# Batch-wise opening, scores sixteen steps ahead, special rows at stride 16, and a moved sum of exponentials in a two-layer attention kernel

## What was changed

The opening takes only batch 0 through projection, transposition and split; batches 1 and 2 are projected between steps of S. The mask product of batch 0 is made by DVE from PSUM, and memsets are shared out between DVE, ACT and POOL. AHEAD goes from 14 to 16. The special rows lie 16 partitions apart (31, 63, 95, 127 in layer 0, eight rows in layer 1), with one load for each pair of edges and one for the maximum. In each group SP issues two of the stack loads, then the spread of the sums, then the other six. ACT stores the maximum at step 1 and loads it at step 5 of a group (before: 3 and 6). `total` moves from step 2 to step 3, behind a PV set; the copy of the sums moves to step 4 and the inversion to step 7.

```diff
-AHEAD = 14
+AHEAD = 16
...
+        if m < B:
+            return (("q", "Q", 0, "hi"), ("q", "Q", 2, "hi"), ("k", "Q", 0, "hi"), ("k", "Q", 1, "hi"),
+                    ("q", "Q", 1, "lo"), ("k", "Q", 2, "lo"))
+        return (("q", "Q", 0, "hi"), ("q", "Q", 1, "lo"), ("q", "Q", 2, "hi"), ("k", "K", 0, "hi"),
+                ("k", "K", 1, "hi"), ("k", "K", 2, "lo"))
 
     def part_buffer(kind, m):
...
+                    tile, edges = (q_tile, q_edges) if i == 6 else (k_tile, k_edges)
+                    if m < B:
+                        dst, src, rows = tile[31:P:32, par, hs], edges[0][m], 4
+                    else:
+                        dst, src, rows = tile[15:P:16, par, hs], edges[1][m - B], 8
+                    sp.dma_start(dst.bitcast(F32), src.unsqueeze(1).broadcast_to([rows, 4, T])).then_inc(stack_loaded[half, par], 16)
+
+            def stack_half(m, half, first=0, last=8):
+                for i in range(first, last):
+                    stack_part(m, half, i)
...
-            sp.wait_ge(edges_set, 1)
-            for r in range(2):
-                sp.dma_start(q_edge_sb[0][:, r], mask).then_inc(keep_loaded, 16)
-            sp.dma_start(bias_col[:, 0:1], bias.unsqueeze(0).broadcast_to([B, 1])).then_inc(keep_loaded, 16)
             sp.dma_start(ident[:, :], ident_in).then_inc(ident_loaded, 16)
-            load_x(1)
             for k, w in (("q1", wq1_t), ("k1", wk1_t), ("v1", wv1_t)):
                 sp.dma_start(w_raw[k], w.rearrange("(c p) o -> p c o", p=P)).then_inc(w_loaded[k], 16)
-            sp.dma_start(w_o[:, :], wo0_t.rearrange("(c p) o -> p c o", p=P)).then_inc(wo_loaded, 16)
+            sp.wait_ge(edges_set, 2)
+            sp.wait_ge(keep_loaded, 48)
+            sp.wait_ge(mrow_step, 4)
+            sp.dma_start(q_edges[0], q_edge_sb[0]).then_inc(edges_stored, 16)
+            sp.dma_start(k_edges[0], k_edge_sb[0]).then_inc(edges_stored, 16)
+            load_x(1)
             sp.wait_ge(edges_set, 5)
-            sp.wait_ge(keep_loaded, 48)
-            for l in range(2):
-                sp.wait_ge(mrow_step, 4 + 4 * l)
-                sp.dma_start(q_edges[l], q_edge_sb[l]).then_inc(edges_stored, 16)
-                sp.dma_start(k_edges[l], k_edge_sb[l]).then_inc(edges_stored, 16)
-            sp.wait_ge(edges_stored, 64)
+            sp.wait_ge(mrow_step, 8)
+            for r in range(2):
+                sp.dma_start(q_edges[1][:, 4 * r:4 * r + 4], q_edge_sb[1]).then_inc(edges_stored, 16)
+                sp.dma_start(k_edges[1][:, 4 * r:4 * r + 4], k_edge_sb[1]).then_inc(edges_stored, 16)
             sp.wait_ge(tiles_set, 2)
-            stack_half(0, 0)
+            stack_half(0, 0, 0, 6)
+            sp.wait_ge(edges_stored, 96)
+            stack_half(0, 0, 6, 8)
             load_mask(1)
             stack_half(0, 1)
             load_x(2)
+            sp.dma_start(w_o[:, :], wo0_t.rearrange("(c p) o -> p c o", p=P)).then_inc(wo_loaded, 16)
+            load_mask(2)
...
+                    stack = None
                     if m < B:
                         if g == 0:
-                            stack_half(m + 1, 1)
+                            stack = (m + 1, 1)
+                        elif m < B - 1:
+                            stack = (m + 2, 0)
+                    elif g < 2 and m + 1 < M:
+                        stack = (m + 1, g)
+                    if stack:
+                        stack_half(*stack, 0, 2)
+                    if gg >= 1:
+                        spread_sums(gg - 1)
+                    if stack:
+                        stack_half(*stack, 2, 8)
...
-            pool.memset(q_edge_sb[0], 0.0).then_inc(edges_set, 1)
-            pool.memset(q_tile[:].bitcast(F32), 0.0).then_inc(tiles_set, 1)
+            pool.memset(zero[:, :], 0.0).then_inc(zero_set, 1)
...
             split_x(0)
...
-            for m in range(3):
+            low_q0(0, 0)
+            low_q0(1, 0)
+            split_x(1)
+            for m in range(1, 3):
                 mask_q(0, m)
                 mask_q(1, m)
                 low_q0(0, m)
                 low_q0(1, m)
                 split_x(m + 1)
-            pool.memset(v1[:, :], 1.0).then_inc(v_set, 1)
...
+                        if m == 4 and s == 6:
+                            pool.memset(v1[:, :], 1.0).then_inc(v_set, 1)
...
-                    dst = q_tile[123:P:4, par, 4 * g:4 * g + 4].bitcast(F32)
-                    act.dma_start(dst.rearrange("a s (q b c) -> a (s q) b c", b=4, c=32),
-                                  max_rows[gg].rearrange("(b hl jq) c -> hl jq b c", b=4, hl=2)).then_inc(max_loaded, 16)
+                    dst = q_tile[63:P:64, par, 4 * g:4 * g + 4]
+                    src = max_rows[gg].rearrange("(b hl jq) c -> hl jq b c", b=4, hl=2)
                 else:
-                    src = max_rows[gg].rearrange("(b ab hl pq) c -> ab hl pq b c", b=4, hl=2, ab=2)
-                    for ab in range(2):
-                        dst = q_tile[64 * ab + 59:64 * ab + 64:4, par, 2 * g:2 * g + 2].bitcast(F32)
-                        act.dma_start(dst.rearrange("a s (q b c) -> a (s q) b c", b=4, c=32), src[ab]).then_inc(max_loaded, 16)
+                    dst = q_tile[31:P:32, par, 2 * g:2 * g + 2]
+                    src = max_rows[gg].rearrange("(b ah pq) c -> ah pq b c", b=4, ah=4)
+                act.dma_start(dst.bitcast(F32).rearrange("a s (q b c) -> a (s q) b c", b=4, c=32), src).then_inc(max_loaded, 16)
...
-            for m in range(3):
-                for half in range(2):
-                    read_unit("Q", half, m)
-                for half in range(2):
-                    high_q0(half, m)
-                if m < 2:
-                    for half in range(2):
-                        read_unit("V", half, m)
-
+            for r in (0, 2):
+                act.dma_start(q_edge_sb[0][:, r], mask).then_inc(keep_loaded, 16)
+            act.dma_start(bias_col[:, 0:1], bias.unsqueeze(0).broadcast_to([B, 1])).then_inc(keep_loaded, 16)
+            act.wait_ge(zero_set, 1)
+            for tile, par, done in ((q_tile, 0, tiles_set), (k_tile, 1, tiles_odd_set)):
+                act.activation(tile[:, par].rearrange("p s t -> p (s t)"), zero[:, :].broadcast_to([P, SLOTS * T]), ACT.Copy).then_inc(done, 1)
+            for half in range(2):
+                high_q0(half, 0)
+                read_unit("Q", half, 0)
+            for half in range(2):
+                read_unit("V", half, 0)
+            act.activation(q_tile[:, 1].rearrange("p s t -> p (s t)"), zero[:, :].broadcast_to([P, SLOTS * T]), ACT.Copy).then_inc(tiles_odd_set, 1)
+            for half in range(2):
+                read_unit("Q", half, 1)
+            for half in range(2):
+                high_q0(half, 1)
+            for half in range(2):
+                read_unit("V", half, 1)
...
             load_max(0)
+            for half in range(2):
+                read_unit("Q", half, 2)
+            for half in range(2):
+                high_q0(half, 2)
+            act.wait_ge(edges_stored, 96)
...
                     exponent(t)
-                    if s % 8 == 6 and gg + 1 < 6 * B:
+                    if s % 8 == 1 and gg + 1 < 6 * B:
+                        store_max(gg + 1)
+                    if s % 8 == 5 and gg + 1 < 6 * B:
                         load_max(gg + 1)
                     if s % 8 == 2 and gg > 0:
                         read_context(gg - 1)
-                    if s % 8 == 3 and 0 < gg <= 2 * B:
+                    if s % 8 == 4 and 0 < gg <= 2 * B:
                         read_sums(gg - 1)
                     for kind, half, n in units_read_at(m, s):
...
-                    if s % 8 == 3 and gg + 1 < 6 * B:
-                        store_max(gg + 1)
...
+            def mask_q0(half):
+                dve.wait_ge(mask_loaded, 16)
+                dve.wait_ge(proj_full["Q"], half + 1)
+                dve.tensor_tensor(raw_k[:, half], misc[:, :], mask_b[:, :], ALU.mult).then_inc(masked, 1)
...
-            dve.memset(k_tile[:].bitcast(F32), 0.0).then_inc(tiles_set, 1)
+            dve.memset(k_tile[:, 0].bitcast(F32), 0.0).then_inc(tiles_set, 1)
+            dve.wait_ge(keep_loaded, 48)
+            mask_rows(0)
             split_w(0, "q0")
-            dve.wait_ge(keep_loaded, 48)
...
+            mask_rows(1)
+            mask_q0(0)
+            split_w(1, "q1")
+            mask_q0(1)
+            split_w(2, "k1")
+            split_w(3, "v1")
...
-                    if s % 8 == 6 and gg > 0:
+                    if s % 8 == 7 and gg > 0:
                         invert(gg - 1)
...
-            for m in range(3):
-                for half in range(2):
-                    unit("Q", half, m, 0, 1)
-                if m < 2:
-                    for half in range(2):
-                        unit("V", half, m, 0, 1)
+            for half in range(2):
+                unit("Q", half, 0, 0, 1)
+            for half in range(2):
+                unit("V", half, 0, 0, 1)
```

(95 more changed lines are left out.)

## What the kernel has to compute

```python
q = xt @ Wq.T                                # layer 0: 8 heads of 32; q is also key and value
scores = scale * einsum('bhqd,bhkd->bhqk', qh, qh)
logits = (scores * cmask + (1.0 - cmask) * NEG) * rmask
attn = softmax(logits, axis=-1)
ctx = einsum('bhqk,bhkd->bhqd', attn, qh)
x = x + transpose(ctx @ Wo.T)
...
Q, K, V = proj(Wq), proj(Wk), proj(Wv)       # layer 1: 16 heads of 16, on the new x
att = einsum('bhqd,bhkd->bhqk', Q, K) / 4 + b
att = softmax(att * m + (1.0 - m) * NEG_INF, axis=-1)
x = x + transpose(einsum('bhqk,bhkd->bhqd', att, V))
```

## Where the time went without the edit

| | |
|---|---|
| time, median of 3 | 1565.21 us (1565.0 to 1573.47) |
| the profiled execution: its own time | 1566.32 us |
| the profiled execution: span | 1564.5 us |
| granted TensorE clock, mean | 0.976 of full speed |
| busy: PE, DVE, ACT, POOL | 1397.0, 1137.0, 956.5, 751.5 us |

### One profiled run, no edit

How to read it: one execution, slowest core, us unless ns; L and a number is a source line. 1 busy time by engine, 2 the same in 40 slices (tenths; PEclk the granted TensorE clock), 3 DMA queues, 4 the chain that set the end, 5 groups by cost and what they waited for, 6 DMA issues and landing times.

```text
span 1564.5 us, 22690 instructions
## 1 busy us (share of the span) xinstructions
PE 1397.0 (89%) x7872; PEld 609.8 (39%) x7872; DVE 1137.0 (73%) x1265; ACT 956.5 (61%) x1089; POOL 751.5 (48%) x524
## 2 busy tenths in 40 slices
PE   3799999999999999989989989988999899899874
PEld 2454444444444445433333333333333333333321
DVE  5687767777777777768777777767887777777781
ACT  2265556555555554546667667666776667677664
POOL 7555555555666564524344434534443543445212
PEclk9999999999999999989999999999999999999898
DMA  6334445555554544343443344344334433433402
GB/s 188 126 115 147 148 148 159 156 156 161 163 151 150 148 147 122 114 131 94 130 118 108 115 132 129 96 125 132 109 116 145 130 103 123 127 96 101 138 25 70
DMA packets 157298, 199.03 MB, mean 127 GB/s; under 512 B 62496, under 2 KB 63904, under 8 KB 157120
## 3 DMA queue, kind: packets, MB, share of 16 engines
q1 hardware_dynamic: 130752, 194.43, 40.6%
q10 hardware_dynamic: 26432, 3.15, 1.4%
HBM read 76.42 MB, written 19.66 MB: 61 GB/s over the span
## 4 chain that ended last, share of the span: by engine, by line
PE 56%; DMA 15%; DVE 9%; ACT 7%; issue 5%; SPq 4%; POOL 1%; ACTq 0%; POOLq 0%; DVEq 0%
PE ctx_bank L809 16%; PE pair L793 16%; PE misc L753 11%; PE pair L776 10%; DMA q_tile<-max_rows 8%; ACT probs L554 6%; DVE row_max L639 4%; DMA resid<-in_x 4%; DVE acc_y L659 4%; SPq L256 2%; PE misc L820 1%; DMA inv_rows<-inv_flat 1%; PE misc L822 1%; ACT v L524 1%; DMA inv_sum<-inv_rows 1%
## 5 line engine op out<-in xcount | busy, mean ns | idle before, releaser
L639 DVE TENSOR_REDUCE row_max<-pair 128x2 f32<-128x1024 f32 x768 | 928.0, 1217 | 272.6 <-PE pair L776 269.1
L554 ACT ACTIVATE probs<-pair 128x1024 f32<-128x1024 f32 x768 | 783.2, 1026 | 540.2 <-PE pair L793 513.5
L793 PE MATMUL pair<-q_tile,k_tile 64*128 64x512 f32 (+1 forms) x1536 | 444.3, 480 | 53.1 <-DMA q_tile<-max_rows 34.8
L776 PE MATMUL pair<-k_tile,q_tile 64*128 64x512 f32 (+1 forms) x1536 | 380.5, 414 | 52.6 <-ACT probs L554 47.4
L809 PE MATMUL ctx_bank<-probs,v 128*32 128x512 f32 x3072 | 416.1, 614 | 4.9 <-ACT ctx_sb L563 3.1
L793 PEld LDWEIGHTS pair<-q_tile,k_tile 64*128 64x128 f32 (+1 forms) x1536 | 179.0, 188 | 492.3 <-issue 293.8
L442 POOL TENSOR_TENSOR ctx_sb<-ctx_sb,inv_sum 128x512 f32<-128x512 f32 x64 | 81.9, 1280 | 422.0 <-DMA inv_sum<-inv_rows 414.7
L776 PEld LDWEIGHTS pair<-k_tile,q_tile 64*128 64x128 f32 (+1 forms) x1536 | 195.4, 191 | 117.4 <-ACT probs L554 80.7
L431 POOL TENSOR_TENSOR acc_y<-probs 128x1024 f32<-128x1024 f32 x64 | 151.2, 2385 | 13.1 <-ACT probs L554 11.4
L440 POOL TENSOR_TENSOR context<-ctx_sb,inv_sum 128x512 f32<-128x512 f32 x32 | 41.1, 1285 | 215.8 <-issue 107.3
L809 PEld LDWEIGHTS ctx_bank<-probs,v 128*32 128x32 f32 x3072 | 61.4, 108 | 138.6 <-issue 131.9
(11 more groups left out here) (64 smaller groups left out, 1036.7 us busy)
## 6 DMA issues: line engine op xcount, KB each, us to landing
q_tile<-hi_q SPq DMA_DIRECT2D x96, 256.0 KB
k_tile<-hi_k SPq DMA_DIRECT2D x96, 256.0 KB
inv_sum<-inv_rows SPq DMA_DIRECT2D x96, 256.0 KB
q_tile<-lo_q SPq DMA_DIRECT2D x48, 256.0 KB
k_tile<-lo_k SPq DMA_DIRECT2D x48, 256.0 KB
x_tile<-in_x SPq DMA_DIRECT2D x16, 512.0 KB, 5.4
mask_b<-in_mask SPq DMA_DIRECT2D x32, 256.0 KB, 5.9
k_tile<-hi_q SPq DMA_DIRECT2D x32, 256.0 KB
```

The source lines that it names most:

```text
L554: act.activation(probs[:, t % RING], pair[t_tenancy(t) % 3][:, :], ACT.Exp, scale=SCALE[layer(m)]).then_inc(exp_done, 1)
L639: dve.tensor_reduce(dst, pair[s_tenancy(t) % 3][:, :], AX.X, ALU.max).then_inc(reduce_done, 1)
L776: done = pe.matmul(bank[:, j], q_tile[rows, par, slot, c * P:(c + 1) * P], k_tile[rows, par, slot], start=True, stop=True)
L793: done = pe.matmul(bank[:, j], k_tile[rows, par, slot, c * P:(c + 1) * P], q_tile[rows, par, slot], start=True, stop=True)
```

## Measured

Slower: a run takes 7.5% more time than it did.

The changed kernel takes 1686.95 us (median of four runs, 1683.27 to 1687.93) against 1569.34 us before: the ratio is 1.0745 (95% interval 1.0701 to 1.0789), slower by 7.5%. The profiled execution took 1683.27 us by its own time, with a span of 1681.5 us and a mean granted clock of 0.952 (before: 0.976).

What follows compares the result with a forecast made beforehand. The prediction took the kernel as bound by TensorE (PE), busy 1397.0 of 1564.5 us. Its terms summed as 1565.2 - 13 - 28 - 3 + 15 = 1536; it predicted 1538 us, range 1512 to 1568.

Steps and rivals of the forecast that it cites:

- The opening: Start of the kernel: first scores near 32 us, first transposed scores at about 54 instead of 66.87; gain about 13 us.
- Cost: Layer 0 stack halves, six loads now behind the spread: slack gone, half a microsecond in each of 30 groups, 15 us lost.
- The ones-matmuls: Ones-matmuls placed beside a PV set: may bring 3 us.
- Maximum rows: PE's 34.8 us of waits after the opening: each load gets about one step more, 28 us gained.
- Scores sixteen ahead: In layer 0 a stack half is wanted eight steps after it could be loaded, before ten; the slack is gone.
- The strongest way to slower: Every stack half lands 2.3 us late, 69 us over 30 groups, time about 1590 us; slower given 0.12.

## Looking back

### Why the prediction was wrong

I forecast 1538 us, faster by over 1% with a chance of 0.67; measured were 1687 us, slower by 7.5%. The main cause is two small moves in the order of work, which together cost 188 us: with the residual load put back ahead of the spread of the sums, and the ones-matmuls, the copy of the sums and the inversion put back one step, and the rest of the change kept, the kernel took 1498.6 us in place of 1687.0.

- **The opening** was forecast to give 13 us, by first transposed scores near 54 us. They came at 46.7 and gave 20 us. The mechanism was right and its size too small.
- **The step that failed first: "Cost", the term of 15 us for stack loads behind the spread.** SP now issues six of the eight stack loads of a half behind the spread of the sums, which waits for ACT's copy. I saw that, followed those loads, and asked only whether they come in time for the scores. They do: PE waited 0.7 us in all for the edge rows that end a stack half, where I had counted 15 us. I did not go on to what stands behind them in the same queue. In layer 0 that is the residual load, which the old order issued ahead of the spread; SP's waits for the copy there grew from 25.6 to 187.2 us. The residual load came about 4 us too late in 15 batches, and PE waited 61.3 us for the addition, since the addition must free the one PSUM bank that the next projection writes. With that load alone moved ahead again the wait was 0.5 us and the kernel took 1624.6 us, 62 us less.
- **The ones-matmuls "may bring 3 us".** This step had the wrong sign. In layer 0 the next projection that takes the bank `misc` stands at step 4 of a group, and ACT's copy out of it moved from step 3 to that same step. With the inversion alone back at its old step PE still waited 35.5 us in 31 places for the copy, and with all three back it no longer did. From 1617.8 to 1567.2 us, the ones-matmuls and the copy, which were moved together, cost 51 us.
- **Maximum rows: 28 us gained.** I held that sixteen steps ahead, an earlier store and one load where two stood give each load about one step more, and that the waits shrink by that much. The lead did grow: in layer 1 a load went out 4.9 us ahead of its group's first exponential, where it had been 2.8 us. But I took the load's own time as fixed. Where PE waited, the rows came 7.3 us after the issue in place of 2.5 (medians), 8.4 in place of 4.2 at the latest, and PE waited 40 us for them in place of 35. With SP's old order and the old three steps put back, and everything kept that was to bring these 28 us, PE still waited 38.8 us. The waits shrank to between 5 and 7 us only in runs that had both the six stack loads behind the spread and the inversion at its old step. Whether those two would do it without sixteen steps ahead was not tested.
- **The inversion** I had priced at nothing. One step later, it held back the queue's load of the inverse sums and two stack loads behind it, so that they met six more and the load of the maximum. That load took 8.2 us to arrive in the batch looked at, and 4.3 us or less where the three went out earlier. With the inversion alone put back, layer 1 went from 894 to 830 us (before the change: 872), its waits for the maximum rows fell to about 5 us, and the kernel took 1617.8 us. That the late inversion is the cause is shown; what slows the load on its way is not, for it was still under way when the DMA engines' share had fallen to 0.27.
- **The clock.** I took the matmuls' durations as given. In layer 0 they took 609.2 us in place of 580.2 for as many of them, at a mean granted clock of 0.95 in place of 1.00, so that 29 of the 114 us lost there came from the lower clock. It was low behind stalls (0.61 over the 4.1 us after one of 4.9 us), and with the residual load and the three steps put back it was 1.00 again, and the matmuls took 577 us.
- **Scores sixteen ahead** I had named as the risk, by late stack halves. They cost nothing: with SP's old order and the old steps, and sixteen ahead kept, layer 0 took 609.0 us against 606.5.

The strongest way to slower that I named gave 1590 us and rested on late stack halves; it was the wrong load. Taken alone, the residual load gives 62 us and the three steps 120; both give 188, which is nearly their sum. SP's whole order is another matter. Put back with the late steps left, it gave only 12 us (1674.6 us), as waits for the row maxima, the context and the copy took the place of the one for the residual; put back together with the steps it added nothing to what they give (1567.6 against 1567.2 us), because the new order costs layer 0 59 us and gives layer 1 55. Why just these waits grow was read from the waits and not tested by itself.

### What to carry to other kernels

SP issued its DMAs here in the order of its program, so that a wait moved forward delayed everything behind it: follow the queue to the last transfer ahead of the next wait, and for each one ask who needs it and when. An earlier issue is a gain only if the transfer takes no longer: here the lead grew by 2.1 us, and the latest load came 4.2 us later after its issue. When an operation on a shared PSUM bank moves by one step, look up who takes the bank next, and at which step. In a kernel whose PE is busy nine tenths of the time, price a stall of some microseconds at more than its length, since the matmuls behind it run at the lower clock.

### What the runs showed of the hardware

- After 4.9 us without matmuls PE's granted clock was 0.61 over the next 4.1 us, and four output-projection matmuls took 3.54 us, where the four ahead of the stall took 1.95 us.
- A load of the maximum rows, issued by ACT, came 8.2 us after its issue where nine larger transfers had gone out from SP in the 6 us around it, and had landed within 4.3 us where three of the nine had gone out some 3 us earlier. The share of the DMA engines does not tell the two apart: it was 0.27 over two of the slow load's last us, and 1.03 around the issue of the quick one.
- Between layer 0 at a granted clock of 0.95 and at 1.00, 2996 matmuls took 609.2 and 577.0 us.
